# Packed constants, and a new order of the first two steps' projections and softmax among the last eight tiles

### Which function is being tuned?

```
h = conv1d(x, 9 taps, 4 groups) + cond @ c_weight.T + fside              # (64, 32, 512)
q, k, v = h @ ((qw - 8) * scales)       # 32 heads of 128, 8 kv heads, scales per 128 rows
q, k = rope(q), rope(k)                 # sequences of 32 tokens
ctx = softmax(causal(q @ k.T / sqrt(128))) @ v
x = x + ctx @ ((qw_o - 8) * scales_o)
att = softmax(gelu(gelu(cond @ W0 + b0) @ W1 + b1) @ W2 + b2)            # 8 kernels
y = (att-mixed 32x32 kernel) @ x + att @ bias_k
x = x + y @ kernel + bias + low-rank parts (gated and shared)
```

### Which lines change?

The constants that came in fourteen DMAs beside the tiles come in four: `con` on SP's queue, then `layers` (taps, condition, the small network's weights, biases, `fb`), `spreads` and `mixk` on ScalarE's. The wait of the first matmul counts two loads instead of five; the small network's later loads are waited for in `att_turned` on VectorE. `h_tile` moves from `work` to `acc`. The last eight tiles carry 4 to 6 pieces each, `AMID`, 41 in all: all 24 of step 0 and 17 of step 1; eleven more follow in `BEHIND`. Scores of step 0 come behind tile 13, the turn of its values behind tile 14, and its softmax runs among tiles 13 to 15. Step 1's three rescales of the values go from ScalarE to VectorE, and `take_wo(0, ...)` comes ahead of `context_lo(0)`.

```diff
-        h_tile = [work[:, 6656 + 512 * s:7168 + 512 * s] for s in range(2)]
+        h_tile = [acc[:, 7168 + 512 * s:7680 + 512 * s] for s in range(2)]
-        CONV_LOADS, MLP_LOADS = 4, 9
+        CONV_LOADS, MLP_LOADS = 2, 2
+        every = [(0, c, kt) for kt in range(KT) for c in (C_K, *chunk_q, C_V)]
+        AMID = [every[5 * i:5 * i + 5] for i in range(5)]
+        AMID.append([(1, C_K, 0)] + [(1, c, 0) for c in chunk_q])
+        AMID.append([(1, C_K, 1)] + [(1, c, 1) for c in chunk_q] + [(1, C_K, 2)])
+        AMID.append([(1, C_K, 3)] + [(1, c, 2) for c in chunk_q] + [(1, C_V, 0)])
+        BEHIND = ((1, C_Q, 3), (2, C_K, 0), (1, C_Q + 1, 3), (1, C_V, 1), (1, C_Q + 2, 3), (2, C_K, 1), (1, C_Q + 3, 3),
+                  (1, C_V, 2), (2, C_K, 2), (1, C_V, 3), (2, C_K, 3))
         # SP
-            sp.dma_start(su["taps"], a["taps"]).then_inc(con_in, 16)
+            sp.dma_start(con[:, :], a["con"]).then_inc(con_in, 16)
+            swap_k(0)
+            turn_k(0)
             load_qk(1)
             load_v(1)
-            swap_k(0)
-            turn_k(0)
+            swap_k(1)
             sp.wait_ge(conv_done, TILES)
             load_wo(0)
             load_xT(0)
-            swap_k(1)
         # POOL
+            softmax_less_max(0)
+            softmax_norm(0)
             cosine_k(1)
             turn_k(1)
+            add_k(1)
+            for h in range(REP):
+                sine_q(1, h)
             take_qk(1, C_K)
         # ACT
-            act.dma_start(con[:, :], a["con"]).then_inc(con_in, 16)
-            for name in ("cwT", "condT", "fb"):
-                act.dma_start(su[name], a[name]).then_inc(con_in, 16)
-            for name in ("w0", "b0", "w1", "b1", "w2", "biask", "sel", "mixk"):
-                act.dma_start(su[name], a[name]).then_inc(set_in, 16)
-            act.dma_start(su["b2"], a["b2"].to_broadcast([BATCH, MIX])).then_inc(set_in, 16)
+            act.dma_start(layers, a["layers"]).then_inc(con_in, 16)
+            act.dma_start(spreads, a["spreads"]).then_inc(set_in, 16)
+            act.dma_start(su["mixk"], a["mixk"]).then_inc(set_in, 16)
...
             for t in range(2 * RAW, TILES):
+                if t == TILES - 1:
+                    exps(0)
+                    copy_v(0)
                 bias_h(t, t % 2)
...
                 hT_high(t, t % 2)
+            take_q(1, 0)
+            rescale_k(2, 0)
+            take_q(1, 1)
+            take_q(1, 2)
+            rescale_k(2, 1)
+            take_q(1, 3)
+            rescale_k(2, 2)
+            take_v(1)
+            take_k(2)
+            context_hi(0)
+            for n in range(1, STEPS - 1):
                 body(n)
         # DVE
+            for t in range(2 * RAW - 1, TILES):
+                if t == 2 * RAW + 4:
+                    cosine_q(0, 0)
+                if t == TILES - 1:
+                    softmax_sum(0)
+                    softmax_reciprocal(0)
+                    turn_probs(0)
+                    rescale_v(1, 0)
+                hT_low(t, t % 2)
...
+                if t == 2 * RAW + 4:
+                    for h in range(1, REP):
+                        cosine_q(0, h)
+                if t == 2 * RAW + 5:
+                    turn_scores(0)
+                    softmax_max(0)
+            cosine_q(1, 0)
+            rescale_v(1, 1)
+            cosine_q(1, 1)
+            cosine_q(1, 2)
+            rescale_v(1, 2)
+            cosine_q(1, 3)
             for h in range(REP):
-                cosine_q(0, h)
+                take_wo(0, h)
+            context_lo(0)
             dve.wait_ge(wo_scale_in, 16)
         # PE
-            pe.wait_ge(con_in, 16 * (CONV_LOADS + 1))
+            pe.wait_ge(con_in, 16 * CONV_LOADS)
+                for n, c, kt in AMID[t - 2 * RAW]:
+                    if n == 0 and kt == 0 and C_Q + 2 <= c < C_V:
+                        pe.wait_ge(hT_ok, 2 * RAW + c - C_V + 1)
+                    if (n, c, kt) == (0, C_V, 0):
                         pe.wait_ge(condT_ok, 1)
+                    if n == 1 and kt == 0 and C_Q <= c < C_V:
+                        pe.wait_ge(q_out, c - C_Q + 1)
+                    piece(n, c, kt)
                 turn_h(t, t % 2)
+                if t == TILES - 3:
+                    scores(0)
+                if t == TILES - 2:
+                    turn_values(0)
+            pe.wait_ge(hT_ok, TILES)
+            for n, c, kt in BEHIND:
+                piece(n, c, kt)
+            pe.wait_ge(q_out, REP * 2)
+            context_of(0)
+            scores(1)
+            for n in range(1, STEPS - 1):
                 body(n)
```

More of the change, by code:

```diff
@@ L106, in build @@
         ident = con[:, IDN:IDN + 128]
-        h_tile = [work[:, 6656 + 512 * s:7168 + 512 * s] for s in range(2)]
+        h_tile = [acc[:, 7168 + 512 * s:7680 + 512 * s] for s in range(2)]
+        LAYERS, SPREADS = FOLDS * 8 + BATCH + 3 * P + 3 + 2 * MIX, P + MIX * BATCH
         o = 1024
@@ L119, in build @@
         assert o <= 4096
+        layers, spreads = work[:, 1024:1024 + LAYERS], work[0:MIX, 1024 + LAYERS:1024 + LAYERS + SPREADS]
         raw = [acc[:, r * BPT * XW:(r + 1) * BPT * XW] for r in range(RAW - 1)]
@@ L230, in bank_thq @@
             return q_bank[r][:, :].rearrange("p (t h q) -> p t h q", t=TPB, h=REP)
+        chunk_q = [C_Q + h for h in range(REP)]
+        every = [(0, c, kt) for kt in range(KT) for c in (C_K, *chunk_q, C_V)]
[5 more added lines that the diff above has]
+                  (1, C_V, 2), (2, C_K, 2), (1, C_V, 3), (2, C_K, 3))
         @block.sync
         def _(sp):
-            sp.dma_start(su["taps"], a["taps"]).then_inc(con_in, 16)
+            sp.dma_start(con[:, :], a["con"]).then_inc(con_in, 16)
             def load_tile(t, r):
@@ L662, in body @@
                 k = n + 2 < STEPS
[L663 to L691, removed]
+                new_wo = n % BLOCKS == 0
+                rescale_q(n + 1, 0)
+                rescale_q(n + 1, 1)
+                exps(n)
+                if new_wo:
+                    take_wo(n, 0)
+                rescale_q(n + 1, 2)
+                take_q(n + 1, 0)
+                take_q(n + 1, 1)
+                copy_v(n)
+                take_q(n + 1, 2)
+                take_q(n + 1, 3)
                 for kt in range(KT - 1):
@@ L708, in _ @@
             for t in range(2 * RAW, TILES):
-                kt = (t - 2 * RAW) // 2
+                if t == TILES - 1:
+                    exps(0)
+                    copy_v(0)
                 bias_h(t, t % 2)
@@ L712, in _ @@
                     hT_high(t - 1, 1)
[L713 to L716, removed]
-                    else:
[L718 to L727, removed]
-                hT_high(t, t % 2)
-            for n in range(STEPS - 1):
+                for n, c, kt in AMID[t - 2 * RAW]:
+                    if c == C_K:
+                        (rescale_k if kt < KT - 1 else lambda n, kt: take_k(n))(n, kt)
+                    elif c == C_V:
+                        if n == 0:
+                            (rescale_v if kt < KT - 1 else lambda n, kt: take_v(n))(n, kt)
+                    elif kt < KT - 1:
+                        rescale_q(n, kt, (c - C_Q,))
+                    else:
+                        take_q(n, c - C_Q)
+                hT_high(t, t % 2)
+            take_q(1, 0)
[9 more added lines that the diff above has]
+            for n in range(1, STEPS - 1):
                 body(n)
@@ L800, in _ @@
         def _(dve):
-            dve.wait_ge(con_in, 16 * (CONV_LOADS + 1))
+            dve.wait_ge(con_in, 16 * CONV_LOADS)
             nc.vector.tensor_tensor(
@@ L860, in att_turned @@
                 dve.wait_ge(su_pe, 5)
+                dve.wait_ge(set_in, 16 * MLP_LOADS)
                 nc.vector.tensor_copy(su["attT"], s_bank[0:MIX, 256:320]).then_inc(su_dve, 1)
@@ L905, in _ @@
             four_tiles(1, (att_spread, ratios, lambda: mix_weights(0, 1), lambda: mix_weights(2, 3)))
[L906 to L911, removed]
             bq = "p (b q) -> p b q"
@@ L979, in add @@
                 def add(*units):
-                    for u in units if n else ():
+                    for u in units:
                         p = n - 1
@@ L984, in body @@
                 turn_scores(n)
-                if 0 < n <= BLOCKS:
+                if n <= BLOCKS:
                     dve.wait_ge(acc_in, 16 * n)
@@ L988, in body @@
                 softmax_max(n)
-                if n == 0:
-                    cosine_q(1, 0)
-                    cosine_q(1, 1)
                 add(1, 2, 3)
@@ L994, in body @@
                 softmax_reciprocal(n)
-                if n == 0:
-                    cosine_q(1, 2)
-                    cosine_q(1, 3)
                 add(4, 5)
@@ L1000, in body @@
                 add(6, 7)
-                if 0 < n < STEPS - 1:
+                if n < STEPS - 1:
                     cosine_q(n + 1, DVE_HEAD)
@@ L1006, in body, with rescale_v @@
                     context_lo(n)
+            def rescale_v(n, kt):
```

(60 more changed lines are left out.)

### What does the profiler show before the change?

The page is one execution under the profiler, slowest core; times in us unless marked ns, Lnnn a source line. Parts: engine busy times, 40 slices in busy tenths (PEclk is TensorE's granted clock), DMA queues, the critical chain, the costliest instruction groups (busy, mean ns, idle before and its releaser), DMA issues. The chain is left out here.

```text
span 886.9 us, 17936 instructions
## 1 busy us (share of the span) xinstructions
PE 866.5 (98%) x6758; PEld 668.5 (75%) x6758; DVE 662.1 (75%) x1019; ACT 660.2 (74%) x1101; POOL 590.5 (67%) x473
## 2 busy tenths in 40 slices
PE   7999899999999999999999999999999999999998
PEld 4345578888888888888888888888888888677776
DVE  0543688888888888888888888888888888877644
ACT  2367778898889888988898889888988898762341
POOL 0404977788687868886787788868886766561342
PEclk8999999999999999999999999999999999999999
DMA  8974332212121212121212121212121111432112
GB/s 296 363 263 131 95 119 73 84 37 72 24 84 37 72 24 84 37 72 26 84 37 72 25 84 37 73 25 84 37 72 24 25 26 24 138 106 50 59 50 71
DMA packets 31876, 70.94 MB, mean 80 GB/s; under 512 B 5232, under 2 KB 11400, under 8 KB 28208
## 3 DMA queue, kind: packets, MB, share of 16 engines
q1 hardware_dynamic: 30240, 69.28, 25.2%
q10 hardware_dynamic: 1552, 0.53, 0.2%
HBM read 48.29 MB, written 4.20 MB: 59 GB/s over the span
## 5 line engine op out<-in xcount | busy, mean ns | idle before, releaser
L967 DVE SCALAR_TENSOR_TENSOR acc<-bank,wo_scale,acc 128x512 f32<-128x512 f32 x512 | 369.7, 739 | 65.7 <-PE bank L1242 63.7
L596 ACT ACTIVATE bank<-bank,scale 128x512 f32<-128x512 f32 x384 | 237.5, 663 | 41.2 <-PE bank L1199 33.7
L1198 PE MATMUL bank<-hT_hi,w 128*128 128x512 f32 x640 | 259.8, 406 | 3.9 <-ACT bank L612 3.6
L1199 PE MATMUL bank<-hT_lo,w 128*128 128x512 f32 x640 | 250.6, 392 | 0.0
L1241 PE MATMUL bank<-ctx_hi,wo 128*128 128x512 f32 x496 | 195.4, 394 | 3.4 <-DVE acc L967 2.7
L1242 PE MATMUL bank<-ctx_lo,wo 128*128 128x512 f32 x496 | 193.9, 391 | 0.0
L414 POOL TENSOR_TENSOR work<-work,con 128x512 f32<-128x512 f32 x128 | 175.2, 1381 | 9.2 <-DVE work L920 2.1
L1198 PEld LDWEIGHTS bank<-hT_hi,w 128*128 128x128 f32 x640 | 120.2, 188 | 48.2 <-ACT bank L612 13.2
L404 POOL TENSOR_TENSOR work<-work,con 128x512 f32<-128x512 f32 x90 | 116.3, 1292 | 51.0 <-ACT work L605 51.0
L1199 PEld LDWEIGHTS bank<-hT_lo,w 128*128 128x128 f32 x640 | 120.7, 189 | 21.2
L1241 PEld LDWEIGHTS bank<-ctx_hi,wo 128*128 128x128 f32 x496 | 93.1, 188 | 30.0 <-DVE acc L967 5.9
(11 more groups left out here) (144 smaller groups left out, 1250.2 us busy)
## 6 DMA issues: line engine op xcount, KB each, us to landing
acc<-in_x_taps SPq DMA_DIRECT2D x12, 1040.0 KB, 6.4
w<-in_qw SPq DMA_DIRECT2D x48, 256.0 KB, 4.3
work<-plain_k SPq DMA_DIRECT2D x64, 128.0 KB, 2.3
work<-work SPq DMA_DIRECT2D x64, 128.0 KB, 2.3
wo_land<-in_wo SPq DMA_DIRECT2D x8, 1024.0 KB, 5.0
wo_land<-in_x_taps SPq DMA_DIRECT2D x4, 1040.0 KB, 6.5
acc<-in_xT SPq DMA_DIRECT2D x4, 1024.0 KB, 6.0
out_x<-acc SPq DMA_DIRECT2D x7, 512.0 KB, 3.3
```

Source lines behind the costliest of these rows:

```text
L596: nc.scalar.activation(q_bank[h][:, :], q_bank[h][:, :], ACT.Copy, scale=scale_of(n // BLOCKS, C_Q + h, kt)).then_inc(q_scaled, 1)
L967: nc.vector.scalar_tensor_tensor(out=at, in0=(s_bank, v_bank)[k % 2][:, :], scalar=wo_scale[:, bass.ds(g * PARTS + KT * h + k, 1)], in1=at ...
L1198: nc.tensor.matmul(dst[:, :], at, hi, start=kt == 0, stop=False, skip_group_check=kt > 0)
L1199: return nc.tensor.matmul(dst[:, :], at, lo, start=False, stop=True, skip_group_check=kt > 0)
```

### What were the times without the change?

| | |
|---|---|
| time, median of 3 | 887.61 us (887.21 to 888.36) |
| profiled execution: time; span | 888.85 us; 886.9 us |
| PE busy | 866.5 us (98%) |
| DVE, ACT, POOL busy | 662.1 (75%), 660.2 (74%), 590.5 us (67%) |
| granted TensorE clock, mean | 0.994 |
| one tile's load | 1,040 KB, 6.4 us from issue to landing (median) |

### Faster or slower?

New time over old: 0.9902, so faster.

The kernel after takes 879.60 us, the median of 4 runs (879.49 to 879.64), against 887.99 us before (887.21 to 888.42). The ratio is 0.9902, with a 95% interval of 0.9886 to 0.9917: 8.4 us less by the medians, 8.7 us by the ratio. The span of the profiled execution is 877.6 us, 9.3 us less than before's; the execution of before that was profiled took 888.85 us, 0.86 us more than before's median, so the traces show a difference that is somewhat larger than the runs do.

A forecast was written before the change was run, and what follows sets the result against it. TensorE, busy for 98% of the span, was taken to bound the kernel, so only its waits and clock could give time: 887.6 - 6.0 (start) - 5.1 (between the tiles and step 1) = 876.5 us, range 871.5 to 882.5.

The forecast's parts named there:

- 6.0 at the start: Up to tile 8: first convolution 3.9 us earlier, up to 2.5 us from the clock; 6.0 us in all.
- second term: Between the tiles and step 1: waits of 3.42 and 1.63 us and low clock shrink, less a new wait; 5.1 us gained.
- up to 2.5 us: First convolution: the idle stretch shrinks to about 1 us, the clock should not fall, up to 2.5 us come back.
- The discount of 0.4 us: At the start: tiles 1 to 3 still arrive at the DMA's pace, so only 6.0 us was taken in all.
- one new wait of about 3 us: Scores of step 1, behind four cosines on VectorE, two rescales and GpSimd's sines: about 3 us of new wait, partly hidden.
- The way to a slower kernel: Last tiles and second scores: waits plus a 2 us clock drop, 10.4 us lost against 8 gained, 890 us; slower: 0.04.

The follow-up runs named there:

- the new order alone: The kernel after with the constants in their fourteen single loads again, new order of projections and softmax kept; 886.42 us, ratio 0.9982 to the kernel before.

### Why was the prediction right in direction and too large in size?

The prediction said that TensorE bounds the kernel, that the same matmuls remain, that time can come only from its waits and its clock, and that what is gained lasts to the end. The first two hold: the number of matmul entries is the same. The last holds too: from the context of step 1 on, every kernel that was run took 758.8 to 759.1 us. That only waits and clock count does not hold in full, as shown below. The measured time is 879.6 us where 876.5 was forecast and 871.5 to 882.5 was given as the range. The gain was forecast as 11.1 us, 6.0 at the start and 5.1 between the tiles and step 1, and is 8.4 us; in the traces the two parts are 6.85 and 2.46 us. So the two terms missed in opposite directions, by 0.85 and by 2.6 us, and the total is nearer than its second term for that reason alone.

**The main cause is the early start.** With the constants packed and nothing else changed, the kernel took 882.3 us beside 888.3 us before; its trace has tile 8's convolution 6.7 us earlier and everything behind as before (86.07 against 86.02 us to the context of step 1, 759.0 us from there on). In the kernel before, TensorE stood 4.28 us for `fb`, 0.5 KB that landed 8.5 us after its issue, fifth in line beside the tiles of 1,040 KB. In the kernel after, 245.5 KB of packed constants land in 3.1 us, and TensorE waits only for tile 0, until 6.95 us. The Trainium skill, "DMA: Bandwidth & Descriptors", section "Queues, rings and completion order", says that each DMA engine goes round between the queues that it has work for, a whole packet at a time; the landing times of 2.4, 5.7, 7.6 and 8.5 us for loads in the order of their issue agree with a small load that takes its turns among a tile's packets, though no run here isolates that mechanism.

**The clock.** The prediction said that with a shorter idle stretch the clock would not fall and the first convolution would give back up to 2.5 us. It gave 2.52 us. In the kernel before the granted clock fell from 1.00 to 0.50, the 1.2 GHz level, while TensorE stood idle from 6.38 to 10.65 us, and was back at 1.00 by 16.5 us, after TensorE had worked since 10.65 us; in the kernel after TensorE was idle for 1.11 us and the clock stayed at 1.00. With eight more matmuls on ones in the kernel before, and the loads as they were, the clock stayed at 1.00 and the convolution took 2.79 us, beside DMA traffic of 402 GB/s where it was 388 GB/s before, so the cause is the clock. The Trainium skill, "TensorE: Matmul & The Clock Gate", Part 1, says that the throttled level is the default and that activity releases it. The durations agree, and not the clock row of the first microseconds, which says 1.00 before TensorE has done anything: in the kernel after, the matmuls on ones took 421 ns each at first and 275 ns each from about 5 us on. So the means of 0.994 and 1.000 do not show the low clock of the first 5 to 6 us, in which TensorE only warmed up.

**What the prediction did not see at the start** is a second gate. With those added matmuls the kernel before ran at the full clock and still took 888.0 us, no measurable difference: the small network's nine single loads, waited for as one, let the next matmul go at 15.05 us only. In the kernel before this gate lay hidden behind the slow convolution, which ended at 16.5 us. The change took away both gates at once, as the small network's first weights came in the early packed load and the wait for the later loads moved from TensorE to VectorE; that is why the clock's 2.5 us counted in full.

**"I take 6.0 us in all"** for the start, with a discount because tiles 1 to 3 arrive at the DMA's pace, was too low. The discount of 0.4 us was not needed: no tile behind the first is waited for. And the first convolution, put at about 7.4 us, started at 6.95, which is the other 0.4 us; 6.85 us were kept.

**The step that failed is the second term, 5.1 us for the middle.** Measured from tile 8's convolution to the context of step 1 it is 2.46 us, and 2.4 us also where the new order alone was tried (83.7 against 86.0 us). The prediction counted 3.42 us of a wait, about 1.5 us of low clock and 1.63 us of another wait as gone, and had one new wait of about 3 us, ahead of the second scores, "partly hidden". The trace has six waits of TensorE in that stretch: 1.50 us for GpSimd's sines of step 0 ahead of the first scores, 1.58 us for VectorE's low part of tile 15, 1.17 us for VectorE's rescale of step 1's values, 1.22 us for the sines ahead of the second scores, and 0.53 and 0.29 us within step 0's output. That is 6.29 us, where the old order had 5.57 (3.42, 0.23, 0.29 and 1.63): the order took away two large waits and made as much in small ones. With GpSimd's sines of the first two steps done for one of sixteen sequences only, the first of the six vanished, the third fell to 0.52 us, and the stretch was 2.55 us shorter, so those two lie on the path. The fourth stayed, at 1.43 us: without the sines the second scores waited for the turned keys, two loads that took from 87.2 to 94.0 us beside the 1,024 KB loads around them.

**What the order did win is busy time.** In that stretch TensorE's busy time fell by 2.78 us, from 80.04 to 77.26 us, while its time not busy rose by 0.32 us. A large part is the clock. In the timeline of TensorE before, four pieces behind the wait of 3.42 us took 3.89 us, from 98.22 to 102.11 us, and the next two, at full clock, 1.36 us; 3.89 - 2 x 1.36 = 1.17 us:

```profile
98.22 0.73 PE L1198 MATMUL bank<-hT_hi,w 128*128 128x512 f32 x1 [3.42 <-ACT bank L612]
...
102.11 0.50 PE L1198 MATMUL bank<-hT_hi,w 128*128 128x512 f32 x1
...
103.47 1.17 PE L1252 MATMUL bank<-work,v_sb 32*128 32x128 f32 x32
```

In the kernel after the clock stayed at 1.00 through all six waits, the longest of them 1.58 us. The rest, about 1.6 us, is most likely spacing: keys and values that alternate and each wait for ScalarE stood 0.68 us apart there (1.36 for two), the pieces within a tile of the new order 0.46 us. For the six pieces this makes 6 x 0.22 = 1.3 us, an estimate from the trace; it was not tried alone. The prediction had no term for it: it put the gain down to waits and clock only.

**The first outputs misled.** The prediction counted its gain up to the third output of step 0, which had waited 1.63 us. It starts 10.51 us earlier than before (112.65 to 102.14), close to the 11.1 us of the forecast. By the context of step 1 only 9.31 us were left: 1.2 us were given back, 0.82 us of them in the waits for VectorE's adds at 110.12 and 112.95 us. With VectorE's `take_wo` put back behind the context's low part, the wait ahead of the third output was back (1.15 us), and the kernel was 0.5 us faster, 879.1 against 879.6 us. The removal of that wait, a part of the 5.1 us, was thus worth nothing.

**The way to a slower kernel** that was named, waits inside every one of the last tiles and a clock drop of another 2 us, came in part only: the five pieces went between convolution and transpose without a wait through tile 13, the low part of tile 15 and the second scores were waited for, 1.58 and 1.22 us, and the clock stayed at 1.00.

The two stretches, the start and the middle, sum to 9.3 us in the traces and the medians differ by 8.4 us. The executions of the kernel before scatter (887.2 to 888.4 us), and the one profiled lay 0.86 us above their median; no further cause was looked for.

### What carries over to other kernels?

A small load that the first real matmul needs should be issued ahead of the large streams, packed with its neighbours: being small did not help it here, 0.5 KB issued fifth landed after 8.5 us and 245.5 KB issued first after 3.1 us. Where a wait at the start is removed, look for the next gate that hid behind it, here the loads waited for as a group of nine. When work is moved ahead of a barrier, count every new dependence per engine and take the gain at a point at least a step behind the change, as a gain at the first operation behind it may still be given back.

### What did the runs show of the hardware?

- The same VectorE operations took unlike times beside GpSimd. In the kernel after, the four `take_wo` took 3.98 us from 93.30 us on, beside GpSimd's sines until 95.91 us and its conversion of weights from there on; put behind the context's low parts they took 2.99 us; with the sines of the first two steps done for one of sixteen sequences only (the short sines) 1.89 us. A cosine product took 1.09 us beside GpSimd's sum of the keys, 1.08 us beside its sines, and 0.68 us where GpSimd idled. In the timelines of VectorE, of the kernel after:

```profile
60.01 0.68 DVE L910 TENSOR_TENSOR work<-work,con 128x512 f32<-128x512 f32 x1
...
88.11 1.09 DVE L910 TENSOR_TENSOR work<-work,con 128x512 f32<-128x512 f32 x1 [1.55 <-ACT work L611]
...
93.30 3.98 DVE L964 TENSOR_SCALAR wo<-wo_land 128x512 fp32r<-128x512 int32 x4
```

and of the kernel with the short sines:

```profile
90.20 0.67 DVE L914 TENSOR_TENSOR work<-work,con 128x512 f32<-128x512 f32 x1
90.80 1.89 DVE L968 TENSOR_SCALAR wo<-wo_land 128x512 fp32r<-128x512 int32 x4
```

  The Trainium skill, "SBUF — State Buffer", section "SBUF: two separate sides", says that VectorE and GpSimd share one pair of ports, which an operation of GpSimd, or one of VectorE with two inputs in SBUF, takes for its whole length while the other stands. The cosines, which have two such inputs, agree in direction: the last one took 1.08 us beside the full sines, and 0.67 us at 90.20 us with the short ones, when GpSimd stood idle. For `take_wo` it is less plain, since its 1.89 us were beside GpSimd too, which then converted weights (one input) instead of multiplying sines (two inputs); no run isolates that.
- Two small loads took 6.7 us where such loads take 2.3 us in the median: the turned keys of step 1, issued at 87.23 us between loads of 1,024 KB in the kernel with the short sines, completed at 93.98 us.
- The granted clock stayed at 1.00 through idle stretches of 1.1 to 1.9 us in every kernel, and fell to 0.50 around the idle stretches of 3.4 to 4.5 us. The level, not the work, then set a factor of 1.9 on the first convolution (5.30 to 2.78 us). In the first microseconds the clock row says 1.00 as well, but there the durations of the matmuls on ones tell another level: in the kernel after 421 ns each at first, 275 ns later.
